# A three-layer graph network and an edge-message layer: 24 of 277 edge blocks of the last layer take their node rows from a one-hot product on TensorE instead of a gather

## The edit

The list `FETCHED` holds 24 blocks, n = 19, 30, ..., 272. For these POOL issues no gather (and the ring's slots are counted over the other 253, `ORDINARY`). Instead PE computes the 128 x 384 node rows, transposed, as a product: for each of the 49 tiles of 128 nodes a one-hot of 128 x 384 (node of the tile against source of the edge) is the moving operand, and the two float32r terms of the tile's rows are the stationary ones, all summed in bank 7 (98 matmuls of 384 columns a block).

- The work is spread over ten steps of the loop, n = f-13 to f-4 for the block f: five tiles in each (`fetch_rows`), which PE issues between the edge products and the wait for the message. ACT then copies bank 7 to SBUF (`keep_fetched`, at n = f-3), and PE adds it to the edge products in their bank by three matmuls with the identity (`turn_fetched`, at n = f-2). DVE copies the bank to `msg` in place of the addition.
- The one-hots are made two steps ahead of PE's use (`HOT_AHEAD`): those of 33 tiles by DVE, one comparison each, from the sources held in bank 6 of PSUM, into a ring of 7; those of the 16 tiles with h % 3 == 1 by ACT, two instructions each (Abs of the distance, then Relu of one minus it), into a ring of 2. The second of the two waits for the ring (`act_set_used`).
- The sources of a fetched block come by a DMA on SP's queue that broadcasts 1.5 KB to 128 partitions; DVE copies them to bank 6.
- In the first 13 steps the halves of `table[3]` are built from rows read back (seven DMAs on SP's queue, two DVE instructions and one ACT instruction a chunk). The semaphores of the halves now count on over the layers. `node_share` moves from bank 7 to bank 2.
- To free two banks `AHEAD` becomes 2 and `EDGE_BANKS` 3.

The diff, cut to its core:

```diff
-AHEAD = 3
-EDGE_BANKS = 4
+AHEAD = 2
+EDGE_BANKS = 3
+FETCH_FROM, FETCH_EVERY, FETCH_LEAD, FETCH_SETS = 19, 11, 13, 5
+FETCHED = list(range(FETCH_FROM, NB - AHEAD, FETCH_EVERY))
+FETCH_TICKS = -(-NTILE // FETCH_SETS)
+ORDINARY = [n for n in range(NB) if n not in FETCHED]
+FETCH_COPY_AT, FETCH_TURN_AT, HOT_AHEAD, SOURCE_AHEAD, DVE_HOTS, ACT_HOTS = -3, -2, 2, 3, 7, 2
+SETS_BY_ACT = [h for h in range(NTILE) if h % 3 == 1]
+SETS_BY_DVE = [h for h in range(NTILE) if h % 3 != 1]
+def portion(n):
+    for k, f in enumerate(FETCHED):
+        i = n - (f - FETCH_LEAD)
+        if 0 <= i < FETCH_TICKS:
+            return k, range(FETCH_SETS * i, min(NTILE, FETCH_SETS * (i + 1)))
+    return 0, range(0)
...
 (SP)
+            def load_sources(k):
+                after(sp, sources_spread, k)
+                after(sp, set_by_act, 2 * len(SETS_BY_ACT) * (k - 1))
+                of = src_rows[0:1, FETCHED[k] * WIDE:(FETCHED[k] + 1) * WIDE]
+                sp.dma_start(sources[:, k % 2], of.to_broadcast([P, WIDE])).then_inc(sources_in, 16)
...
 (POOL)
-                for n in range(BLOCKS[l]):
+                for m, n in enumerate(ORDINARY if l == 3 else range(BLOCKS[l])):
-                        after(pool, pre_ready, n - LAPS + 1)
+                        if m >= LAPS:
+                            pool.wait_ge(pre_ready, ORDINARY[m - LAPS] + 1)
...
 (ACT)
+                    def set_of(k, h):
+                        u = hot_number(k, h, SETS_BY_ACT)
+                        act.wait_ge(sources_in, 16 * (k + 1))
+                        after(act, set_by_act, 2 * u)
+                        nc.scalar.activation(distance[:, :], sources[:, k % 2], ACT.Abs, scale=-1.0, bias=node_col[:, h:h + 1]).then_inc(set_by_act, 1)
+                        act.wait_ge(set_by_act, 2 * u + 1)
+                        after(act, act_set_used, u - ACT_HOTS + 1)
+                        nc.scalar.activation(hot_by_act[:, u % ACT_HOTS], distance[:, :], ACT.Relu, scale=-1.0, bias=1.0).then_inc(set_by_act, 1)
+                    def keep_fetched(k):
+                        act.wait_ge(dve_set_used, len(SETS_BY_DVE) * (k + 1))
+                        after(act, edge_fetched, k)
+                        nc.scalar.copy(fetched, bank[7][:, 0:WIDE]).then_inc(fetch_copied, 1)
                     for n in range(NB + SILU_AT):
+                        for k in fetched_at(n, FETCH_COPY_AT):
+                            keep_fetched(k)
...
                         nc.scalar.activation(msg[:, n % NMSG], msg[:, n % NMSG], ACT.Silu).then_inc(msg_ready, 1)
+                        if n < NCH:
+                            node_half(n)
+                        k, sets = portion(n + HOT_AHEAD)
+                        for h in sets:
+                            if h in SETS_BY_ACT:
+                                set_of(k, h)
...
 (PE)
+            def fetch_rows(n):
+                k, sets = portion(n)
+                for h in sets:
...
+                    if h in SETS_BY_ACT:
+                        u = hot_number(k, h, SETS_BY_ACT)
+                        pe.wait_ge(set_by_act, 2 * u + 2)
+                        hots, used = hot_by_act[:, u % ACT_HOTS], act_set_used
+                    else:
+                        u = hot_number(k, h, SETS_BY_DVE)
+                        pe.wait_ge(set_by_dve, u + 1)
+                        hots, used = hot_by_dve[:, u % DVE_HOTS], dve_set_used
+                    for a in range(2):
+                        mm = nc.tensor.matmul(bank[7][:, 0:WIDE], halves[:, h, a, :], hots,
+                                              start=(h == 0 and a == 0), stop=(h == NTILE - 1 and a == 1))
+                    mm.then_inc(used, 1)
...
                         if n + AHEAD < NB:
                             edge_products(n + AHEAD)
+                        for k in fetched_at(n, FETCH_TURN_AT):
+                            turn_fetched(k)
+                        fetch_rows(n)
                         if 1 <= n < NCH + 1:
                             node_share(n - 1)
                         pe.wait_ge(msg_ready, n + 1)
...
 (DVE)
                 def add_features(n):
+                    if n in FETCHED:
+                        dve.wait_ge(edge_fetched, FETCHED.index(n) + 1)
+                        after(dve, block_summed, BLOCKS_BEFORE[3] + n - NMSG + 1)
+                        nc.vector.tensor_copy(msg[:, n % NMSG].rearrange("p t d -> p (t d)"), edge_bank(n)[:, 0:BT * D]).then_inc(pre_ready, 1)
+                        return
...
+                def set_of(k, h):
+                    u = hot_number(k, h, SETS_BY_DVE)
+                    dve.wait_ge(sources_spread, k + 1)
+                    after(dve, dve_set_used, u - DVE_HOTS + 1)
+                    nc.vector.tensor_scalar(hot_by_dve[:, u % DVE_HOTS], spread, node_col[:, h:h + 1], None, ALU.is_equal).then_inc(set_by_dve, 1)
...
                         if ADD_LAG <= n < NB + ADD_LAG:
                             add(n - ADD_LAG)
+                        if n < NCH:
+                            node_high(n)
+                            node_low(n)
+                        for k in fetched_at(n, -FETCH_LEAD - SOURCE_AHEAD):
+                            spread_sources(k)
+                        k, sets = portion(n + HOT_AHEAD)
+                        for h in sets:
+                            if h in SETS_BY_DVE:
+                                set_of(k, h)
```

More of the change, by code:

```diff
@@ L490, in chunk_tiles, with hot_number @@
             return chunk_bank(stage, k)[:, 0:n * P].rearrange("p (j d) -> p j d", j=n)
+        spread = bank[6][:, 0:WIDE]
+        def hot_number(k, h, sets):
+            return len(sets) * k + sets.index(h)
         def update_bank(c):
@@ L635, in _ @@
                         load_edges(h)
+                        if at // 2 + 2 < -(-NCH // 2):
+                            load_nodes(at // 2 + 2)
+                        for k in range(1, len(FETCHED)):
+                            if FETCHED[k - 1] - FETCH_LEAD in (at, at + 1):
+                                load_sources(k)
                         for n in (at, at + 1):
@@ L1085, in edge_products, with turn_fetched @@
                     mm = nc.tensor.matmul(edge_bank(n)[:, j * D:(j + 1) * D], efT[:, h % NEF, t * P:(t + 1) * P],
-                                          mw[:, 1, :], start=True, stop=True)
+                                          mw[:, 1, :], start=(j == 0 or n not in FETCHED), stop=n not in FETCHED)
                 mm.then_inc(edge_mm, 1)
+            def fetch_rows(n):
+                k, sets = portion(n)
+                for h in sets:
+                    if h == 0:
+                        after(pe, fetch_copied, k)
+                    if k == 0 and (h % JC == 0 or h == sets[0]):
+                        pe.wait_ge(hv["half0_ready"], halves_before(3) + h // JC + 1)
+                        pe.wait_ge(hv["half1_ready"], halves_before(3) + h // JC + 1)
+                    if h in SETS_BY_ACT:
[6 more added lines that the diff above has]
+                        hots, used = hot_by_dve[:, u % DVE_HOTS], dve_set_used
+                    for a in range(2):
+                        mm = nc.tensor.matmul(bank[7][:, 0:WIDE], halves[:, h, a, :], hots,
+                                              start=(h == 0 and a == 0), stop=(h == NTILE - 1 and a == 1))
+                    mm.then_inc(used, 1)
+            def turn_fetched(k):
+                n = FETCHED[k]
+                pe.wait_ge(fetch_copied, k + 1)
+                for j in range(BT):
+                    mm = nc.tensor.matmul(edge_bank(n)[:, j * D:(j + 1) * D], fetched[:, j * P:(j + 1) * P], ident[:, :], start=False, stop=(j == BT - 1))
+                mm.then_inc(edge_fetched, 1)
             def node_share(c):
@@ L1092, in node_share @@
                 after(pe, st[4]["z_ready"], c)
-                nc.tensor.matmul(bank[7][:, 0:n * P], uw[:, 0, :], hT[:, cols(c, n)], start=True, stop=True).then_inc(st[4]["z_mm"], 1)
+                nc.tensor.matmul(bank[2][:, 0:n * P], uw[:, 0, :], hT[:, cols(c, n)], start=True, stop=True).then_inc(st[4]["z_mm"], 1)
             def chunk_convolve(k):
```

128 lines of the change are left out of this document (100 added, 28 removed).

## The computation

```
h = relu(layernorm(x))
# layers 0, 1, 2 (a convolution each, with relu and a residual between them)
agg = segment_sum(h[src], dst) / max(degree, 1);  h = agg @ W_l.T + b_l + h @ W_r.T
x = x + h3;  nodes = relu(layernorm(x))
# the last layer
messages   = silu(concat([nodes[src], edge_features]) @ mw1 + mb1)
aggregated = segment_sum(messages, dst)
updated    = silu(concat([nodes, aggregated]) @ uw1 + ub1) @ uw2 + ub2
out = x + nodes + updated
```

## Where the time went without the edit

| what | value |
|---|---|
| median of 3 runs (lowest, highest) | 2440.96 us (2438.24, 2446.26) |
| the profiled execution's own time | 2437.29 us |
| its span, first to last instruction | 2435.5 us |
| mean granted TensorE clock | 0.779 of full |
| busy over the span: PE, PEld, DVE, ACT, POOL | 81%, 62%, 44%, 45%, 78% |
| the chain that ended last, by engine | POOL 47%, PE 20%, issue 11%, DVE 4% |
| gathers: count, busy, mean of one | 1644, 1606.1 us, 977 ns |

### One profiled run, no edit

One profiled execution on the slowest core, in us unless ns is written; L12 is line 12 of the kernel. 1 busy time (PEld: TensorE's weight loads), 2 busy tenths in 40 slices (PEclk: granted clock), 3 DMA queues, 4 the chain that ended last, 5 costly groups with the idle time before them and its releaser, 6 DMA issues.

```text
span 2435.5 us, 39997 instructions
## 1 busy us (share of the span) xinstructions
PE 1983.3 (81%) x10734; PEld 1513.3 (62%) x10734; DVE 1073.5 (44%) x3131; ACT 1107.7 (45%) x2015; POOL 1901.2 (78%) x3381
## 2 busy tenths in 40 slices
PE   1589999999699998999999677777777778777776
PEld 0244555444387876687777466666676677766675
DVE  8877878776433333644444322222222222222222
ACT  4776777666487775776677221111111111111111
POOL 4488888887588885888864388888888888888886
PEclk9889999999899999999999765555555555555555
DMA  4389989887598786687776333333333333333331
GB/s 120 115 294 307 302 296 312 294 285 261 187 286 266 250 257 202 190 265 232 246 223 212 112 101 103 113 110 110 104 110 108 105 108 109 109 110 105 113 102 50
DMA packets 262395, 443.74 MB, mean 182 GB/s; under 512 B 34709, under 2 KB 211032, under 8 KB 255512
## 3 DMA queue, kind: packets, MB, share of 16 engines
q1 hardware_dynamic: 196744, 259.07, 34.7%
q0 software_dynamic: 58224, 119.35, 16.6%
q10 hardware_dynamic: 7200, 62.72, 6.5%
HBM read 360.58 MB, written 80.42 MB: 181 GB/s over the span
## 4 chain that ended last, share of the span: by engine, by line
POOL 47%; PE 20%; issue 11%; DVE 4%; DMA 2%; ACT 1%; DVEq 1%; POOLq 0%; ACTq 0%
POOL gath L772 42%; PE bank L1055 9%; POOL early_rest L777 5%; PE bank L1005 3%; PE bank L1063 2%; DMA gath<-table,src_sb 1%; PE bank L1024 1%; PE bank L1085 1%; DVE msg L1553 1%; PE bank L1100 1%; PE bank L1127 1%; PE bank L1237 1%; ACT shared L897 1%; PE bank L1101 0%; DVE acc L1713 0%
## 5 line engine op out<-in xcount | busy, mean ns | idle before, releaser
L772 POOL DMA_INDIRECT gath<-table,src_sb x1644 | 1606.1, 977 | 389.3 <-issue 350.4
L1005 PE MATMUL bank<-onehot,msg 128*128 128x31 f32 x1662 | 381.2, 383 | 259.6 <-DVE onehot L1459 152.1
L1005 PEld LDWEIGHTS bank<-onehot,msg 128*128 128x128 f32 x1662 | 355.7, 310 | 327.2 <-ACT msg L943 322.5
L943 ACT ACTIVATE msg<-msg 128x384 f32<-128x384 f32 x277 | 144.7, 522 | 891.5 <-DVE msg L1553 891.5
L1055 PE MATMUL bank<-unit,halves 128*128 128x500 f32 x1960 | 511.1, 408 | 17.8 <-ACT unit L517 12.6
L517 ACT CAST unit<-region 128x500 fp32r<-128x500 f16 x840 | 454.1, 606 | 104.0 <-PE bank L1055 101.2
L1553 DVE TENSOR_TENSOR msg<-bank,gath 128x384 f32<-128x384 f32 x277 | 154.5, 558 | 698.5 <-issue 361.4
L860 ACT CAST shared<-bank 128x490 f32 x600 | 373.6, 623 | 144.3 <-PE bank L1027 111.1
L1085 PE MATMUL bank<-mw,region 128*128 128x128 f32 x1662 | 422.0, 423 | 0.8 <-DVE shared L1600 0.8
L1055 PEld LDWEIGHTS bank<-unit,halves 128*128 128x128 f32 x1960 | 363.4, 194 | 92.5 <-ACT unit L517 21.8
L1085 PEld LDWEIGHTS bank<-mw,region 128*128 128x128 f32 x1662 | 366.1, 316 | 12.4 <-issue 10.9
(11 more groups left out here) (149 smaller groups left out, 1365.2 us busy)
## 6 DMA issues: line engine op xcount, KB each, us to landing
region<-counts SPq DMA_DIRECT2D x196, 875.0 KB
counts<-shared ACTq DMA_DIRECT2D x50, 1225.0 KB
region<-in_edge_T SPq DMA_DIRECT2D x138, 384.0 KB, 3.2
gath<-table,src_sb POOLq DMA_INDIRECT x1644
table<-shared SPq DMA_DIRECT2D x36, 256.0 KB, 2.3
table<-parts SPq DMA_DIRECT2D x12, 384.0 KB, 2.6
acc<-in_x SPq DMA_DIRECT2D x12, 256.0 KB, 5.3
shared<-in_x SPq DMA_DIRECT2D x12, 256.0 KB
```

The costliest lines, as they stand in the source:

```text
L772: pool.indirect_dma_start(out=(gath if l > 0 else gath_parts)[:, BT * place + j, :], out_offset=None, in_=table[l], in_offset=bass.Indirec ...
L943: nc.scalar.activation(msg[:, n % NMSG], msg[:, n % NMSG], ACT.Silu).then_inc(msg_ready, 1)
L1005: mm = nc.tensor.matmul(summed_in(l, n)[:, 0:W], of, onehot[:, n % HOTS, j, :], start=(j == 0), stop=(j == BT - 1))
```

## On the chip

Faster: a run takes 3.0% less time than it did.

The changed kernel takes 2367.37 us (median of 4 runs, 2366.49 to 2371.64) against 2440.09 us: a ratio of 0.970, 95% interval 0.9685 to 0.9715, so 72.7 us less. The forecast was 2376, 64 us less. The granted clock over the whole span rose from 0.779 to 0.967.

The account below looks back on a forecast made before the run. POOL's issue of gathers, 1.253 us each, was taken to bound the last layer. With PE's loop bounding afterwards, (41.4-38.4) x 24 = 72 less 7.5 gives 64.5 us: 2372.8 profiled, median 2376 us, range 2350 to 2432.

Parts of the forecast that it names:

- POOL's 90.2 us: Last layer, POOL: 24 blocks x 3 = 72 gathers of 1.253 us removed, 90.2 us off POOL.
- PE's loop: Last layer while fetching: 33.9 us of PE work plus 4.5 of waiting, 38.4 us per 11 blocks against POOL's 37.6.
- stalls, forecast 4.5: PE waiting on the chain set use, Relu, Silu, message sum, latency 1.33 us: 4.5 us per 11 blocks.
- work, forecast 33.9: PE per 11 blocks at clock 1.00: sums and edge products 14.6, 98 matmuls 17.5, turning 0.7, updates 1.1; 33.9 us.
- the forecast's places: Position (0 to 4) among a step's sets of the one ACT's Relu awaits; 1, 2, 3 stall 0.25, 0.61, 0.97 us.
- rival A: Last layer: POOL bounds after all, latency 0.1 us less at each place or matmul nearer 0.17; 2353 us, chance 0.18.
- B: Last layer: PE's loop costs more, 0.233 us a matmul, 41.7 us a period; 2455 us, half 2415; chance 0.16.
- The clock: PE in the last layer, 88% busy, gets clock near 1.0; rival of staying low up to 3014 us, chance 0.10.
- Costs off the path: Last layer: DVE's 31 us and ACT's 23 per 11 blocks hidden; comparison 0.5 us, Abs and Relu 0.52 each.
- The end: Last eight blocks, which have no fetch, run on POOL as before; no gain counted.
- The sum: Whole kernel: (41.4-38.4) x 24 = 72, less 7.5, gives 64.5 us; profiled execution 2372.8, median 2376.
- The start: First 13 steps: 7 us for table halves and node shares, 0.5 for POOL's node index; 7.5 us charged.

## Looking back

### Why the prediction was right

- *POOL's 90.2 us.* 88 us between the medians, 90 by the ratio, in the kernel that only drops the gathers.
- *PE's loop, forecast 38.4 us a period.* Measured 38.91 between the turns. Between the starts of PE's last fetching matmul of a step and of the first of the sum lie 0.173 us where PE doesn't stand. What lies above that, summed over the ten steps of a fetch, is 4.8 us of stalls, forecast 4.5, which leaves 34.1 of work, forecast 33.9. The steps follow the forecast's places: the medians are 0.21, 0.56 and 1.13 us for places 1, 2 and 3 (forecast 0.25, 0.61 and 0.97), and nothing for place 0. The last is near for another reason than the one given: in these steps ACT's own Relu, Abs and Relu in a row, from place 0 on, end later than the wait for place 3 would. The matmuls of 384 columns start 0.173 us apart, and 0.26 for the first two of a step; 0.179 was taken. Opening this loop, by either of two edits, brings the time to POOL's floor. So the forecast was right that the loop and not POOL bounds: rival A (2353 us) came out 14 us low, and B (2455, or 2415 for half of it) far high.
- *The clock.* 1.00 from 1414 us to the end. My argument went by PE's busy share, and these rows don't bear it out: without the fetches PE is busy 82% at clock 0.54, and with half of them 85 to 87% at either level. Long pauses don't explain the low level either: in the kernel before, 1460 to 2400 us, PE never idles longer than 3.3 us, and the clock is at 0.50 for 93% of the time. What held is the forecast level; that the fetches' wide matmuls bring it up is what the kernel with half of them shows.
- *Costs off the path.* The comparison is 613 ns, outside the bounds that I gave (303 to 558), and the Abs 606 where 522 was taken. As loads both were hidden, as the kernel with all gathers shows; but the Abs lies in the row of ACT's work that ends last in the steps of place 3. In the theory of the kernel with six tiles a step the comparison's length is a term of DVE's loop, which no run isolates. The rows I bounded by had no scalar read from each partition, and an addition was taken for the upper end without a reason. The Abs reads such a scalar too, beside its int32 input; float32 activations with one per partition (L1020, 712 ns for 512 columns) come to some 620 for 384, an estimate by the step between ACT's copies of 512 and 384 columns (570 and 477), so the int32 input need not be the cause.
- *The end, forecast "as before".* This term failed: -20.4 us. When PE's loop is slower than POOL, POOL stands up to seven blocks ahead of it, and the last eight blocks, which have no fetch, run from the full ring at PE's pace: 12.5 us instead of 30.4. The kernel that only drops the gathers, paced by POOL to the end, takes 27.5 there: 3 of the 17.9 us are gathers left out, and 15 are POOL's lead. Against the same kernel the loop had lost 31.9 us between Silu 6 and 268 (932.5 against 900.6), so the end gives half of it back. The other 2.5 come behind the last Silu, where the clock is 1.00 in the changed kernel and 0.50 before.
- *The sum.* By the two profiled executions 69.4 us were gained where 64.5 was forecast, and that is partly luck: to Silu 268 the gain was 49.0 and not 64.5, and the end gave 20.4 where nothing was counted.
- *The start.* 7.5 us were charged for it, apart from the loop. The 4.9 us before the first Silu are not shown to come from the change: the first Silu starts at 1388.0 in the kernel before with two banks fewer, and between 1382.5 and 1390.3 in the kernels that have all the edits of the start. From Silu 0 to 13 the changed kernel takes 57.4 us against 50.7 before, but with ACT one step ahead, and the same start otherwise, 48.0. So these 6.7 us are the loop again, and not the halves of the table or the node shares.

### What to carry to other kernels

When one engine makes operands for another a fixed number of steps ahead, into a short ring, look at what stands behind the ring's wait in its program. Here a ring of 2 filled two steps ahead put the Silu of a block behind matmuls that TensorE executes just before it needs that Silu. Making the operands one step later was worth 18 to 19 us, and the same on the other ring (with the sources spread a step later) 28 to 32 us. An engine that runs ahead of a slower loop builds up a lead, and where the loop's extra work ends before the program does, the lead is used up: here 15 of 32 us came back, so a loop's excess per period is not all lost.

### What was not expected of the hardware

TensorE's clock fell and rose with the kind of work at nearly the same busy share: 0.50 with PE busy 85 to 87% over narrow matmuls, 1.00 with the 384-column ones among them, within the same run. Comparisons read from SBUF rather than PSUM are over a quarter shorter (441 against 612 ns) and cost GpSimd, on the mean, 22 ns a gather and 40 ns a small memset, unevenly: 134 of 656 gathers took over 1.0 us, and a memset that a comparison overlaps took 215 ns.
